# The memory's gate formed inside the last causal jobs, and another order of expert loads

## The chip, the cores and the metric

The kernel runs as one program on the 8 cores of one Trainium2 chip. Each core has TensorE (matmuls), VectorE, ScalarE, GpSimd and SyncE (here the only engine that issues DMAs). The metric is the device time in microseconds of the slowest core. The cores don't talk to each other: each computes all it needs, and gives out a quarter of one sequence.

## The reference

Two sequences of 1024 tokens with 128 channels go through two layers. What the change touches:

- Layer 0 attention: causal attention with 16 heads of 8 channels, and beside it a memory. Each token gives each head a write line and a read line (6 coordinates, normalised). A head's score at token t is the sum over earlier tokens s of 0.99^(t-s) times (read line of t paired with write line of s) squared. Then

```
gate = sigmoid(x @ memg_w + memg_b)
gated = (sigmoid(mem_score * mem_scale) * gate).mean(over heads)
out = (seq_out + gated * (x @ memv_w + memv_b)) @ out_w + out_b
```

- Expert layers: 8 experts, each with a first matrix 128x512, a gelu and a second matrix 512x128. They are used four times: layer 0 on all 16 token tiles, layer 0 on the 8 tiles of the core's own sequence, layer 1 (with a ninth, shared expert) on these 8 tiles, and layer 1 on the 2 tiles (a quarter of the sequence) that the core gives out.

Between them are another full attention, a windowed attention, and the attention of the quarter's queries.

## The kernel before

Tiles of 128 tokens lie on the partitions; `PLAN` is the order of the stages: experts on all tiles, causal attention, experts on the own sequence, full attention and experts (layer 1), windowed attention, quarter attention and experts.

An attention stage works in jobs of two heads; the causal one has 16 jobs (8 per sequence) of 9 chunks of scores, each 128x1024 with both heads side by side. `Mode.schedule()` writes out one list of events by hand: each event has a time counted in jobs and a rank, the list is sorted by them, and every engine walks through the same list and does its own part of each event, in that order. "scores", "values", "take" and "gather" are the products; "max" events (12 per job) find the rows' maxima of the next job, half a job ahead and more; "split" and "rows" bring them into the stacked queries through GpSimd, TensorE, ScalarE and a DMA (SyncE, L721); "norm" divides by the sums and writes the head outputs into `AO` (L1955, L1956). The maxima of the last job end at time 14.4, its rows are at 14.65. TensorE's results for scores, maxima, rows and memory go through a ring of three double banks ("slots").

The memory is worked on in the same list: "lines" steps on GpSimd form the lines and their products; "norms", "roots", "rnorms" normalise; for each of the 16 tiles "mem_write" (three transposes, then a scan on VectorE, L1935), "mem_read" (three transposes, one product, L1944) and "mem_sums" (three small matmuls, L1950) stand at times `MEM_START + MEM_STEP * (t + m / 3)`. The scores land in `score_in`, the gate's inputs in `gates`, the memory's values in `mem_tok`. `mem_taken` counts the steps that VectorE has finished, three per tile.

After the causal attention ScalarE's and VectorE's `memory_gate` form sigmoids, their product and mean (`gated`), `add_memory` adds `gated` times the values to `AO` tile by tile (L1991), and only then `ao_ready` lets TensorE's `out_proj` turn the outputs (L937), ScalarE copy them (L1559) and TensorE project them (L1353); VectorE adds the result to `X` (L1974). GpSimd has no work after the "gather" of job 13 until the full attention.

Expert loads: SyncE's `experts` issues, per expert e with buffer e % 2, the first matrices into `W1` (L643) once the former ones in that buffer are split (`w1_split`), and the second ones into `W2` (L647) once the expert that used that buffer is done (`y_done`). A wait holds up everything behind it in SyncE's program. VectorE's `prepare` splits `W1` into a high and a low part (`W1S`, L1799 and L1801). TensorE runs the up-projection of a block (L1025) and then the down-projection of the block before it (L1038). In the last stage there is one block of 256 tokens per expert, and `prepare(e + 2)` comes after the gelus of expert e and before the addition of its result (L1774).

Of the kernel before, what the change touches and what calls it, by code (L numbers as in the profile page):

```python
# [7 lines left out]
ALU = mybir.AluOpType  # L8
# [8 lines left out]
P = 128  # L17
# [101 lines left out]
LINE_STEPS = 12  # L119
MEM_START, MEM_STEP = 3.7, 0.73  # L120

# [3 lines left out]
class Mode:  # L125
# [58 lines left out]
    def schedule(self):  # L184
# [28 lines left out]
        if self.kind == "causal":  # L213
            for step in range(LINE_STEPS):
                put(step - 1 - self.lead, 2, "lines", step, 0)
            for at, what in ((2.4, "norms"), (2.5, "roots"), (2.7, "rnorms")):
                put(at, 2, what, 0, 0)
            for t in range(NT):
                for m, what in enumerate(("mem_write", "mem_read", "mem_sums")):
                    put(MEM_START + MEM_STEP * (t + m / 3), 0, what, t, 0)  # L220
# [25 lines left out]
def build(nc, d, out):  # L246
# [4 lines left out]
    with ExitStack() as ctx:  # L251
# [9 lines left out]
        def sem(name):  # L261
            return ctx.enter_context(nc.semaphore(name))
# [217 lines left out]
        mem_ready, mem_taken = sem("mem_ready"), sem("mem_taken")  # L480
        sig_in, sig_out = sem("sig_in"), sem("sig_out")

        x_final, out_stored = sem("x_final"), sem("out_stored")
# [133 lines left out]
        def _(sp):  # L617
# [11 lines left out]
            def experts(layer, tiles, since=0, until=None):  # L629

                w1, w2 = d[f"L{layer}_ffn_W1"], d[f"L{layer}_ffn_W2"]
                nblk = len(quads(tiles))
                last = EXPERTS + layer if until is None else until
                for e in range(since, last):
                    k = e % 2
                    if e < EXPERTS:
                        first, second = w1[e], w2[e]
                    else:
                        first, second = d["L1_ffn_rW1"], d["L1_ffn_rW2"]
                    if n.w[k]:  # L640

                        sp.wait_ge(w1_split[k], n.w[k])
                    sp.dma_start(W1[k][:, :], first).then_inc(w1_in[k], 16)  # L643
                    if n.w[k]:

                        sp.wait_ge(y_done, n.u + 2 + nblk * max(e - 1, 0))
                    sp.dma_start(W2[k][:, :, :], second.rearrange("(c p) o -> p c o", p=P)).then_inc(w2_in[k], 16)  # L647
                    n.w[k] += 1
                if last == EXPERTS + layer:
                    n.u += nblk * last  # L650
# [111 lines left out]
        def _(pool):  # L762
# [114 lines left out]
            def attention(mode):  # L877
# [7 lines left out]
                for what, j, _ in mode.schedule():  # L885
                    if what == "lines":
                        memory_step(j)
                    elif what == "split":

# [505 lines left out]
        def _(act):  # L1395
# [127 lines left out]
            def attention(mode):  # L1523

                H = mode.H
                for what, j, x in mode.schedule():
# [20 lines left out]
                    elif what == "roots":  # L1547

                        act.wait_ge(norm_in, 1)
                        act.activation(norm[:, :, :, :], norm[:, :, :, :], ACT.Sqrt).then_inc(norm_out, 1)  # L1550
                n.g += H * mode.jobs
                n.p += H * mode.jobs
                n.splits += mode.jobs

            def out_proj(mode):

                for quad in quads(mode.out_tiles):
# [4 lines left out]
                    act.sem_inc(aot_ready, 1)  # L1562

            def memory_gate():

                act.wait_ge(sig_in, 1)
                act.activation(gates[:, :, :], gates[:, :, :], ACT.Sigmoid).then_inc(sig_out, 1)

                act.wait_ge(sig_in, 2)
                act.activation(score_in[:, :, :], score_in[:, :, :], ACT.Sigmoid).then_inc(sig_out, 1)  # L1570

# [4 lines left out]
            for kind, arg in PLAN:  # L1576
# [4 lines left out]
                elif kind == "attn":  # L1581
                    norm_turn(arg.normed, with_experts=True)
                    project(arg)
                    attention(arg)
                    if arg is CAUSAL:
                        memory_gate()
                    out_proj(arg)
# [10 lines left out]
        def _(dve):  # L1598
            n = Count()

            def link(ins):

                n.step += 1
                ins.then_inc(dve_step, 1)
                dve.wait_ge(dve_step, n.step)
# [282 lines left out]
            def attention(mode):  # L1888
# [5 lines left out]
                for what, j, x in mode.schedule():  # L1894
# [10 lines left out]
                    elif what == "rnorms":  # L1905

                        dve.wait_ge(norm_out, 1)
                        dve.reciprocal(rnorm[:, :, :, :], norm[:, :, :, :]).then_inc(rnorm_ready, 1)
                    elif what == "max":

# [65 lines left out]

            def memory_gate():

                dve.wait_ge(mem_taken, 3 * NT)
                dve.sem_inc(sig_in, 1)  # L1980

                dve.wait_ge(sig_out, 2)
                link(dve.tensor_tensor(score_in[:, :, :], score_in[:, :, :], gates[:, :, :], ALU.mult))
                link(dve.tensor_reduce(gated[:, :], score_in[:, :, :], AX_X, ALU.add))
                link(dve.tensor_scalar(gated[:, :], gated[:, :], 1.0 / HEADS, None, ALU.mult))

            def add_memory():

                for t in range(NT):
                    a = heads_of(t, CAUSAL)  # L1990
                    ins = dve.scalar_tensor_tensor(a, memval[:, t, :].rearrange("p (h d) -> p h d", h=HEADS),  # L1991
                                                   gated[:, t:t + 1], a, ALU.mult, ALU.add)
                link(ins)
                dve.sem_inc(ao_ready, 1)

# [16 lines left out]
            for kind, arg in PLAN:  # L2012
# [12 lines left out]
                if arg is CAUSAL:  # L2025
                    memory_gate()
                    add_memory()
                out_proj(arg)
# [85 lines left out]
```

## Time and profile before

| | us |
|---|---|
| median of 3 runs | 1333.83 (1333.54 to 1337.43) |
| the profiled execution, its own time | 1335.24 |
| its slowest span, core 0 | 1333.4 |
| other cores' spans | 1327.0 to 1332.2 |
| busy on core 0: TensorE / VectorE / ScalarE / GpSimd | 1132.3 / 727.1 / 627.2 / 150.3 |

The span runs from the first to the last instruction of a core. Busy times are sums over single instructions; a busy TensorE is not one at its peak. On core 0 the stages lie about like this: experts on all tiles to 260 us, causal attention to 576, its output projection to 591, experts to 718, full attention to 943, experts to 1085, windowed attention to about 1180, quarter attention to 1279, the last experts to 1331. In the profile's terms PE is TensorE, PEld its weight loads, DVE VectorE, ACT ScalarE, POOL GpSimd, SPq SyncE's issues of DMAs. The chain of waits goes back from the last instruction to what released each step.

### The profile page before, as it was taken

To read this page: it belongs to the slowest core of one execution; us is meant where nothing else is said; L and a number is where in the kernel's file an instruction comes from. 1 tells how busy PE (TensorE), PEld (TensorE's weight loads), DVE (VectorE), ACT (ScalarE), POOL (GpSimd) and SP (SyncE) were. 2 spreads that over 40 slices of the span, in tenths; PEclk is the share of its full clock that TensorE was granted. 3 is DMA by queue.
4 is the path that set the end of the run, shared out by engine and by line. 5 is a ranking of instruction groups with operands and counts; after the bars stand their busy time and mean duration, and the time that the engine had idled before them with its cause. 6 is when DMAs were issued, how large, how long until landed. Compare 5 with 4: busy or idle time off the path is not lost.

```text
span 1333.4 us, 26545 instructions; the slowest of 8 cores (1327.0 to 1333.4 us)
## 1 busy us (share of the span) xinstructions
PE 1132.3 (85%) x11087; PEld 770.9 (58%) x11087; DVE 727.1 (55%) x1527; ACT 627.2 (47%) x862; POOL 150.3 (11%) x331
## 2 busy tenths in 40 slices
PE   4999999879799889959997499998799975963877
PEld 4999999634354444549995022222589953651457
DVE  5322222587888777655224788885432254535833
ACT  3434444436555555644443077777544431421752
POOL 4000000147631010000003000000000000100100
PEclk9999999879899999978998589999799997956979
DMA  6000000032111111000110311101011105103113
GB/s 145 19 17 16 17 25 1 4 39 32 18 26 27 27 25 16 14 22 25 32 41 2 37 25 14 26 1 33 9 32 33 40 5 156 42 1 93 34 48 99
DMA packets 46585, 44.01 MB, mean 33 GB/s; under 512 B 8865, under 2 KB 32514, under 8 KB 46466
## 3 DMA queue, kind: packets, MB, share of 16 engines
q1 hardware_dynamic: 46466, 42.32, 14.6%
q8 instruction: 88, 1.44, 0.4%
q14 instruction: 31, 0.25, 0.1%
HBM read 26.04 MB, written 5.44 MB: 24 GB/s over the span
## 4 chain that ended last, share of the span: by engine, by line
PE 63%; DVE 22%; ACT 4%; DMA 4%; SPq 4%; issue 3%; DVEq 0%; ACTq 0%
PE pO L1038 18%; PE banks L1025 15%; DVE negmax L1918 14%; PE pO L1240 7%; PE banks L1183 4%; PE banks L1205 4%; PE pO L1254 2%; SPq L672 2%; PE banks L1163 2%; PE pO L937 2%; DMA QS<-max_rows 1%; DVE XN L1634 1%; PE banks L966 1%; DVE W L1935 1%; PE pO L1136 1%
## 5 line engine op out<-in xcount | busy, mean ns | idle before, releaser
L1918 DVE TENSOR_REDUCE negmax<-banks 128x2 f32<-128x1024 f32 (+4 forms) x384 | 397.1, 1065 | 116.7 <-PE banks L1183 63.5
L1461 ACT ACTIVATE hidden<-banks,bias 128x512 f32<-128x512 f32 (+1 forms) x300 | 190.0, 662 | 260.9 <-PE banks L1025 260.7
L1038 PEld LDWEIGHTS pO<-W,hidden 128*128 128x128 f32 x2256 | 263.2, 192 | 4.8
L1038 PE MATMUL pO<-W,hidden 128*128 128x128 f32 x2256 | 264.1, 275 | 0.0
L1774 DVE SCALAR_TENSOR_TENSOR X<-pO,coef,X 128x128 f32<-128x128 f32 x282 | 79.9, 344 | 310.7 <-PE pO L1038 310.6
L1025 PE MATMUL banks<-XS,W1S 128*128 128x512 f32 (+1 forms) x900 | 221.4, 397 | 8.7 <-DVE W1S L1801 5.7
L1536 ACT ACTIVATE XN<-banks 128x1024 f32<-128x1024 f32 x160 | 163.4, 1026 | 90.4 <-PE banks L1163 53.8
L1025 PEld LDWEIGHTS banks<-XS,W1S 128*128 128x128 f32 x900 | 163.7, 197 | 41.8 <-DVE W1S L1801 6.8
L1183 PE MATMUL banks<-KS,QS 48*128 48x512 bf16 x704 | 134.5, 393 | 59.0 <-DVE negmax L1918 26.9
L1205 PE MATMUL banks<-QS,KS 51*128 51x512 bf16 (+3 forms) x768 | 122.0, 349 | 28.7 <-DVE negmax L1918 19.6
L1183 PEld LDWEIGHTS banks<-KS,QS 48*128 48x128 bf16 x704 | 33.5, 95 | 169.2 <-issue 98.8
L1536 ACT ACTIVATE PT<-banks 128x1024 f32<-128x1024 f32 x80 | 82.0, 1025 | 51.6 <-PE banks L1163 28.5
L1536 ACT ACTIVATE PT_more<-banks 128x1024 f32<-128x1024 f32 x80 | 82.1, 1026 | 45.5 <-PE banks L1163 27.6
L1240 PE MATMUL pO<-XN,VJ 128*32 128x256 f32 (+1 forms) x1472 | 102.3, 357 | 0.4 <-ACT XN L1536 0.3
L1163 PE MATMUL banks<-halves 64*128 64x128 bf16 (+3 forms) x1216 | 94.4, 236 | 0.0
L1205 PEld LDWEIGHTS banks<-QS,KS 51*128 51x128 bf16 x768 | 32.8, 95 | 85.1 <-DVE negmax L1918 41.2
L1163 PEld LDWEIGHTS banks<-halves 64*128 64x128 bf16 x1216 | 59.4, 100 | 22.2 <-issue 2.9
L1546 ACT ACTIVATE max_rows<-banks 48x128 bf16<-48x128 bf16 (+1 forms) x40 | 10.6, 264 | 101.8 <-PE banks L1305 101.8
L937 PE MATMUL pO<-const,XN 128*128 128x128 f32 x84 | 21.4, 410 | 41.6 <-DVE XN L1634 19.5
L812 POOL TENSOR_TENSOR X<-X,out_bias 128x2048 f32<-128x2048 f32 (+1 forms) x2 | 6.8, 3422 | 403.5 <-DVE XN L1634 403.5
L1240 PE MATMUL pO<-PT,VJ 128*32 128x256 f32 (+1 forms) x736 | 51.7, 360 | 0.0
L1240 PE MATMUL pO<-PT_more,VJ 128*32 128x256 f32 (+1 forms) x736 | 51.4, 358 | 0.0
(230 smaller groups left out, 1009.3 us busy)
## 6 DMA issues: line engine op xcount, KB each, us to landing
W<-in_L_ffn_W_dram SPq DMA_DIRECT2D x64, 256.0 KB, 3.2
k_stack_dram<-Kp SPq DMA_DIRECT2D x12, 272.0 KB, 3.6
KS<-k_stack_dram SPq DMA_DIRECT2D x28, 102.0 KB
KS<-Kp SPq DMA_DIRECT2D x52, 51.0 KB
QS<-Qp SPq DMA_DIRECT2D x50, 48.0 KB
KS<-Kp SPq DMA_DIRECT2D x52, 34.0 KB
QS<-Qp SPq DMA_DIRECT2D x50, 32.0 KB
q_stack_dram<-Qp SPq DMA_DIRECT2D x6, 256.0 KB, 3.3
```

The source lines that it names most:

```text
L672: sp.dma_start(into, rows).then_inc(stack_in[k], 16)
L937: ins = pe.transpose(bank[:, q * P:(q + 1) * P], a, ident)
L1025: ins = pe.matmul(pU[c][:, 0:w], W1S[k][wp][:, c * P:(c + 1) * P], XS[xp][:, blk, 0:w], start=(m == 0), stop=(m == 2))
L1038: ins = pe.matmul(y[:, r * P:(r + 1) * P], hidden[u % 2][:, c, r * P:(r + 1) * P], W2[k][:, c, :], start=(c == 0), stop=(c == FC - 1))
L1163: ins = pe.matmul(o[m], selected(hh, m), mask, start=False, stop=(m == 1), skip_group_check=True)
L1183: ins = pe.matmul(o[:, 0:w], Q[:, t * P:(t + 1) * P], K[:, WIN + at:WIN + at + w], start=True, stop=not last, skip_group_check=True)
L1205: ins = pe.matmul(o[:, x:x + count * P], K[:, WIN + kt * P:WIN + (kt + 1) * P], Q[:, q * P:(q + count) * P], start=(x == 0), stop=not caus ...
L1240: ins = pe.matmul(o, w, tiles, start=(c == 0 and m == 0), stop=(c == mode.H - 1), skip_group_check=True)
L1461: act.activation(hidden[u % 2][:, c, 0:w], pU[c][:, 0:w], ACT.Gelu, bias=bias1[k][:, c:c + 1]).then_inc(gelu_done, 1)
L1536: act.activation(PT[at % PT_RING], pair.rearrange("p h f -> p (h f)"), ACT.Exp, scale=SCALE).then_inc(exp_done, 1)
L1774: ins = dve.scalar_tensor_tensor(X[:, t, :], pO[u % 2][:, r * P:(r + 1) * P], coef[:, e, t:t + 1], X[:, t, :], ALU.mult, ALU.add)
L1918: dve.tensor_reduce(dst, src, AX_X, ALU.max, negate=True).then_inc(a_free, 1)
```

## The change

Three things are changed together.

- The list of events: a memory tile every 0.68 jobs instead of 0.73, and four new events for the causal stage: "gate_exp" at 14.6 (ScalarE: exp(-x) of the gate's inputs and of the scores, instead of two sigmoids after the stage), "gated" at 14.8 (VectorE: one over the product of the two sums 1 + exp(-x), then sum and mean over the heads), "scale_values" at 14.9 (GpSimd: the values of each of the 16 tiles times `gated`), "add_own" at 15.8 (VectorE: adds the scaled values of the first sequence, whose heads are jobs 0 to 7, in one operation).
- After the stage only `add_memory(1)`, the addition for the second sequence, is left ahead of `ao_ready`, which it signals itself.
- SyncE issues the first matrices of expert e+1 before the second matrices of expert e.

```diff
-MEM_START, MEM_STEP = 3.7, 0.73
+MEM_START, MEM_STEP = 3.7, 0.68
...
-            for at, what in ((2.4, "norms"), (2.5, "roots"), (2.7, "rnorms")):
+            for at, what in ((2.4, "norms"), (2.5, "roots"), (2.7, "rnorms"), (14.6, "gate_exp"), (14.8, "gated"),
+                             (14.9, "scale_values"), (15.8, "add_own")):
...
+                def load_first(e):
+
+                    k = e % 2
+                    if n.w[k]:
+
+                        sp.wait_ge(w1_split[k], n.w[k])
+                    n.w[k] += 1
+                    sp.dma_start(W1[k][:, :], w1[e] if e < EXPERTS else d["L1_ffn_rW1"]).then_inc(w1_in[k], 16)
+
+                def load_second(e):
+
+                    k = e % 2
+                    if n.w2[k]:
+
+                        sp.wait_ge(y_done, n.u + 2 + nblk * max(e - 1, 0))
+                    n.w2[k] += 1
+                    sp.dma_start(W2[k][:, :, :], (w2[e] if e < EXPERTS else d["L1_ffn_rW2"]).rearrange("(c p) o -> p c o", p=P))\
+                      .then_inc(w2_in[k], 16)
+
+                load_first(since)
                 for e in range(since, last):
...
+                    if e + 1 < last:
+                        load_first(e + 1)
+                    load_second(e)
...
+                    elif what == "scale_values":
+
+                        pool.wait_ge(gated_ready, 1)
+                        for t in range(NT):
+                            ins = pool.tensor_scalar(memval[:, t, :], memval[:, t, :], gated[:, t:t + 1], None, ALU.mult)
+                        ins.then_inc(values_scaled, 1)
...
+                    elif what == "gate_exp":
+
+                        act.wait_ge(sig_in, 1)
+                        act.activation(gates[:, :, :], gates[:, :, :], ACT.Exp, scale=-1.0).then_inc(sig_out, 1)
+
+                        act.wait_ge(mem_taken, 3 * NT)
+                        act.activation(score_in[:, :, :], score_in[:, :, :], ACT.Exp, scale=-1.0).then_inc(sig_out, 1)
...
+                    elif what == "gated":
+
+                        dve.wait_ge(sig_out, 2)
+                        link(dve.tensor_scalar(gates[:, :, :], gates[:, :, :], 1.0, None, ALU.add))
+                        link(dve.scalar_tensor_tensor(score_in[:, :, :], score_in[:, :, :], 1.0, gates[:, :, :], ALU.add, ALU.mult))
+                        link(dve.reciprocal(score_in[:, :, :], score_in[:, :, :]))
+                        link(dve.tensor_reduce(gated[:, :], score_in[:, :, :], AX_X, ALU.add))
+                        dve.tensor_scalar(gated[:, :], gated[:, :], 1.0 / HEADS, None, ALU.mult).then_inc(gated_ready, 1)
+                    elif what == "add_own":
+
+                        dve.wait_ge(o_free, n.o + 2 + HEADS // 2)
+                        link(add_memory(0))
...
+            def add_memory(b):
+
+                dve.wait_ge(values_scaled, 1)
+                mine = AO[:, :, b * HEADS:(b + 1) * HEADS, :].rearrange("p t h d -> p t (h d)")
+                return dve.tensor_tensor(mine, mine, memval[:, b * TB:(b + 1) * TB, :], ALU.add)
...
                 if arg is CAUSAL:
-                    memory_gate()
-                    add_memory()
+                    add_memory(1).then_inc(ao_ready, 1)
```

## Rows read from the trace of the kernel before

**Rows 1.** Spans of the cores: us, mean granted TensorE clock.

```profile
core 0: 1333.4 us, clock 0.914
...
core 4: 1332.2 us, clock 0.908
```

**Rows 2.** Windows: length; busy us of PE, PEld, DVE, ACT, POOL; clock; DMA share; GB/s.

```profile
400.00:540.00 140.00, 127.21 (x1735) 68.82 (x1734) 109.32 (x182) 76.42 (x85) 15.21 (x52) 1.00 0.16 23
...
555.00:573.00 18.00, 17.83 (x269) 9.38 (x265) 2.76 (x10) 14.83 (x16) 0.83 (x4) 1.00 0.21 61
```

**Rows 3.** Chain that ended last, after the causal attention: start, us, what.

```profile
575.39 0.30 DVE AO L1956
...
575.69 6.13 issue
```

**Rows 4.** Timeline, same place: start, us, engine, line, operation, idle before.

```profile
576.25 0.42 DVE L1983 TENSOR_TENSOR score_in<-score_in,gates 128x256 f32<-128x256 f32 x1 [0.57 <-ACT score_in L1570]
...
577.37 4.29 DVE L1991 SCALAR_TENSOR_TENSOR AO<-mem_tok,gated,AO 128x128 f32<-128x128 f32 x16
...
590.14 0.69 DVE L1974 TENSOR_TENSOR X<-banks,X 128x512 f32<-128x512 f32 x1 [0.20 <-PE banks L1353]
```

**Rows 5.** Single lines: count, ns min/median/max, first and last start.

```profile
L1801 DVE TENSOR_TENSOR W1S<-W,W1S x34: 691/692/694, 24.2 to 1324.5; 128x512 fp32r<-128x512 f32 x34
...
L1908 DVE RECIPROCAL rnorm<-norm x1: 3343/3343/3343, 343.8 to 343.8; 128x512 f32<-128x512 f32 x1
...
L874 POOL COPY VJ<-V x32: 288/289/787, 280.9 to 1270.5; 128x128 f32<-128x128 f32 x32
...
L810 POOL TENSOR_SCALAR LX<-X,mv,rstd x10: 791/792/862, 721.0 to 1195.8; 128x128 f32<-128x128 f32 x10
```

**Rows 6.** Windows, same columns: TensorE idle after the causal attention, then back at work.

```profile
576.00:578.00 2.00, 0.00 (x0) 0.00 (x0) 1.65 (x6) 0.22 (x1) 0.00 (x0) 0.65 0.00 0
...
586.00:588.00 2.00, 2.00 (x14) 1.83 (x13) 0.69 (x1) 1.48 (x2) 0.00 (x0) 0.79 0.00 0
```

**Rows 7.** Timeline of the last job's start; SyncE's issues of the jobs' rows.

```profile
557.51 0.27 ACT L1546 ACTIVATE max_rows<-banks 48x128 bf16<-48x128 bf16 x1 [0.40 <-PE banks L1305]
...
558.62 0.11 PEld L1205 LDWEIGHTS banks<-QS,KS 51*128 51x128 bf16 x4 [0.65 <-DVE W L1935]
...
560.59 0.54 PE L1315 MATMUL banks<-const,hidden 128*112 128x128 f32 x3
...
563.14 0.84 PE L1325 MATMUL banks<-const,W 112*128 112x16 f32 x6
...
294.24 1.56 SPq L721 DMA_DIRECT2D QS<-max_rows  x2
...
322.63 1.54 SPq L721 DMA_DIRECT2D QS<-max_rows  x2
...
431.46 1.55 SPq L721 DMA_DIRECT2D QS<-max_rows  x2
...
468.59 1.55 SPq L721 DMA_DIRECT2D QS<-max_rows  x2
```

**Rows 8.** Chain in the last expert stage; who waited for L643's loads.

```profile
1298.32 1.63 PE banks L1025 x12
...
1299.95 1.80 PE pO L1038 x16
...
1319.63 4.35 DMA W<-in_L_ffn_rW_dram
...
  DVE W1S L1799: 15.5, 6
```

**Rows 9.** TensorE's ups: core 0, expert 8; core 4, experts 2 and 8.

```profile
1325.21 1.69 PE L1025 MATMUL banks<-XS,W1S 128*128 128x256 f32 x12 [2.27 <-DVE W1S L1801]
...
1299.50 1.70 PE L1025 MATMUL banks<-XS,W1S 128*128 128x256 f32 x12
...
1323.94 1.69 PE L1025 MATMUL banks<-XS,W1S 128*128 128x256 f32 x12 [0.17 <-DVE W1S L1801]
```

More of the change, by code:

```diff
@@ L481, in build @@
         sig_in, sig_out = sem("sig_in"), sem("sig_out")
+        gated_ready, values_scaled = sem("gated_ready"), sem("values_scaled")
         x_final, out_stored = sem("x_final"), sem("out_stored")
@@ L633, in experts @@
                 last = EXPERTS + layer if until is None else until
-                for e in range(since, last):
+                def load_first(e):
                     k = e % 2
[L636 to L639, printed above, removed]
                     if n.w[k]:
                         sp.wait_ge(w1_split[k], n.w[k])
-                    sp.dma_start(W1[k][:, :], first).then_inc(w1_in[k], 16)
-                    if n.w[k]:
-                        sp.wait_ge(y_done, n.u + 2 + nblk * max(e - 1, 0))
-                    sp.dma_start(W2[k][:, :, :], second.rearrange("(c p) o -> p c o", p=P)).then_inc(w2_in[k], 16)
-                    n.w[k] += 1
+                    n.w[k] += 1
[3 more added lines that the diff above has]
+                    if n.w2[k]:
+                        sp.wait_ge(y_done, n.u + 2 + nblk * max(e - 1, 0))
+                    n.w2[k] += 1
+                    sp.dma_start(W2[k][:, :, :], (w2[e] if e < EXPERTS else d["L1_ffn_rW2"]).rearrange("(c p) o -> p c o", p=P))\
+                      .then_inc(w2_in[k], 16)
+                load_first(since)
+                for e in range(since, last):
+                    if e + 1 < last:
+                        load_first(e + 1)
+                    load_second(e)
                 if last == EXPERTS + layer:
@@ L1562, in out_proj @@
                     act.sem_inc(aot_ready, 1)
[L1564 to L1570, printed above, removed]
             bank = s_take()
@@ L1584, in _ @@
                     attention(arg)
-                    if arg is CAUSAL:
-                        memory_gate()
                     out_proj(arg)
@@ L1975, in out_proj @@
                 dve.wait_ge(v_free, n.v + 2)
[L1977 to L1994, printed above, removed]
+            def add_memory(b):
+                dve.wait_ge(values_scaled, 1)
+                mine = AO[:, :, b * HEADS:(b + 1) * HEADS, :].rearrange("p t h d -> p t (h d)")
+                return dve.tensor_tensor(mine, mine, memval[:, b * TB:(b + 1) * TB, :], ALU.add)
             def select_quarter():
@@ L2025, in _ @@
                 if arg is CAUSAL:
-                    memory_gate()
-                    add_memory()
+                    add_memory(1).then_inc(ao_ready, 1)
                 out_proj(arg)
```

## The prediction

> **What bounds the kernel now.** I read the spans of the cores first, then the chain of waits, then the timelines around the places that the diff touches. The profiled execution took 1335.24 us with a slowest span of 1333.4 us, so 1.8 us lie outside the span; the median of the three runs is 1333.83, 1.4 us below it. My sum starts from 1335.24, and the 1.4 come off at the end. The cores are unequal: core 0 is the slowest, core 4 only 1.2 us behind [rows 1]. No engine bounds the whole. In the dense causal jobs TensorE is busy 127 of 140 us and VectorE 109; in their tail, where no max is left, TensorE is busy 17.83 of 18 us and VectorE nearly idle [rows 2]. Two stretches stand out as waits. After the causal attention the last normalisation (L1956) starts at 575.39, and 6.13 us of the chain's "issue", a link it could not follow, lie between its end and TensorE's next work at 581.82 [rows 3]. The timeline fills them: product with the gate, reduction, scaling, and 16 additions in 4.29 us [rows 4]. And in the last expert stage (one block of tokens per expert) the chain goes through the landing of first matrices, up to 4.35 us, between an up (1.63) with its down (1.80) and the next [rows 8].
>
> **Part 1: the gate's chain.** Between the last normalisation and the first transpose one addition over 128x1024 is left, which signals directly. A two-input VectorE operation takes 0.42 us for 256 columns and 692 ns for 512 [rows 4, 5]; the slope carried to 1024 gives 1.23 us. With 0.03 to start and 0.05 to be seen, TensorE starts 1.3 us after 575.69 instead of 6.13: **4.8 us saved**. ScalarE's table load and sigmoids ended inside this gap and go with it.
>
> The clock could add to this. It is full until 1.5 us after TensorE went idle (575.06), then half, and full again only at about 587 [rows 6], so the transposes and part of the projections run at half. The new idle time is 1.95 us, and TensorE's work ahead of it is the same, so a fall at about 576.6 still lies inside it, and the rise follows the restart as before. I take nothing for it. If the clock stayed up, ScalarE's copies would pace the transposes (all turned and copied after 3.2 us) and the projections would take 0.9 us per quad, as eight records of a down-projection do [rows 8]: the last addition would end 6.8 us after the restart. Now it ends at 590.83, 9.0 after it [rows 4]: 2.2 us more.
>
> **Part 2: the work moved into the tail.** Event times count jobs; a job has 9 chunks. ScalarE's two exponentials come at 14.6, just ahead of the last job's rows (14.65), copied at 557.51 [rows 7]; call 557.2 T. The last memory sums come at 14.35 now, before it. From T to 575.69 were 18.5 us. Out of them go the last tile's two sets of transposes (0.5 each), a stall on its scan (0.3, half of the weight load's wait) and its sums (0.8): 2.1 us [rows 7]. But the last job's rows have less ahead of them: exponentials (up to 0.84), copy 0.27, two issues 1.44 and a landing of at most 1.8, together up to 4.4 us, while the scores that need them could start 3.3 us after T. I take 0.5 for this wait and 0.3 for ScalarE's lateness elsewhere; bounds 0 and 2.0. The stretch becomes 17.2 us, and the last normalisation's reciprocal is due at T + 16.6.
>
> VectorE's new gate chain: addition 0.3, addition with product 0.42, reciprocal, reduction 0.42, scaling 0.17. The reciprocal is dear: 3343 ns for 512 columns [rows 5], so 1.75 us for 256 (between 0.42, were it like the others, and 3.34). With the links 3.3 us, done at T + 4.2. VectorE is idle there; behind it is queued only the normalisation of job 14, for which nobody waits.
>
> GpSimd then scales 16 times 128x128. No row shows that operation. A copy of such a tile takes 289 ns, a TENSOR_SCALAR with two operations and two scalars 792 [rows 5]. One operation with one scalar should lie between; I take the mean, 0.54 us, since it does half of the second row's work: 8.6 us in all, done at T + 12.9. Nothing is behind it on GpSimd. The first half of the addition (1.23 us of VectorE, queued in front of the last normalisation) is over by T + 16.6 as long as a scaling takes less than 0.69 us. Cost nothing; with 0.79 each it is 1.5 us late, with 0.29 nothing. The Trainium skill (GPSIMD Engine Reference, Engine selection) has one-input elementwise operations on GpSimd at roughly line rate. By it the 16 would take about 5 us and be covered; the copy row agrees with it and the two-operation row does not.
>
> **Part 3: memory steps every 0.68 jobs instead of 0.73.** The tiles are still 16. What lay behind 14.4, where the maxima end, was tile 15 and the sums of tile 14, 1.3 tiles, and now lies in the dense jobs. The first two job intervals, without tiles, last 14.2 us in the mean, later ones with 1.37 tiles 18.6 [rows 7], so a tile costs about 3.2 us there, everything that goes with it included; TensorE's own part is 1.9. That makes 1.3 tiles cost 2.5 (if only TensorE's part counts) to 4.2; I take 3.3, for TensorE has few gaps left [rows 2]. The tail gets back the 2.1 of Part 2 and 0.8 for the other sums. So Parts 2 and 3 together: 3.3 + 0.5 + 0.3 - 2.1 - 0.8 = **1.2 us lost**. Bounds: 4 lost (all of the waits, 4.2 for the tiles, and the steps meeting the jobs badly) and 1.5 gained.
>
> **Part 4: the order of the loads.** First matrices of expert e+2 were queued on SyncE behind second matrices of e+1, which wait for the down of e-1; now they are behind those of e, one expert earlier. In dense stages nothing waits for W1: all 15.5 us of waits for it are six waits of the last stage [rows 8]. There an expert without waits takes TensorE 1.63 + 1.80 = 3.43 us [rows 8]. The loop for first matrices now spans 3 experts: issue of the second ones 0.43, landing up to 4.35, split 1.2, up and down 3.43, at most 9.4 us against 10.3. Second matrices have 5.06 us from release to use, and need up to 4.8. So TensorE is next. Core 0: the up of expert 2 starts at 1298.3; it, its down and the bias matmuls take 3.97 us, experts 3 to 7 17.15, and expert 8 starts at 1319.4 instead of 1325.21: 5.8 us. Core 4: 1299.50 + 3.97 + 17.15 = 1320.6 instead of 1323.94: 3.3 us [rows 8, 9]. At a stage's start the second matrices of expert 1 now wait for the split of expert 0, here 1287.4; they land by 1292 and are needed at 1299.8. In the other stages the same margin is over 10 us. Bounds for core 4: 0 and 3.5.
>
> **The sum.** Core 0: 4.8 - 1.2 + 5.8 = 9.4, a span of 1324.0. Core 4: 4.8 - 1.2 + 3.3 = 6.9, a span of 1325.3, the slowest now. The slowest span falls by 8.1: 1335.24 - 8.1 = 1327.1, and 1.4 less for the median: **1325.7**.
>
> **The rivals.** (A) GpSimd is late: at 0.79 us per scaling the half addition holds up the last normalisation by 1.5 us, 1327.2. For it: the only row of that opcode. Against: that row has two operations. (B) Another wait takes the place of the one for W1: 512 KB per 3.43 us instead of per 4.4 lengthens the landings, and second matrices have only 0.3 us to spare. Core 4 gains nothing, 1329. Against: the same two transfers run back to back today, and the longest of these landings, 4.35 us, still fits. (C) The clock stays up after the causal stage: 1323.5. Against: it fell 0.4 us before the new restart. (D) Slower: the denser memory steps lengthen every dense job, since each holds one of three slots until VectorE has emptied it. It decides at 0.75 us more per job over 11 jobs (even) and 1.1 (slower by 0.3%): 1338. For it: a tile costs 3.2 us in place of its own 1.9 [rows 7]. Against: a job gets a tenth of a tile more, 0.3 us. That the moved chain isn't off the end at all would need inputs that come late; they are ready 18 us early.
>
> **Numbers.** Forecast 0.52 (its own range 1323.5 to 1328), A 0.13, B 0.15, C 0.10, D 0.10. 0.3% is 4 us, about what a measurement can tell from no change. Faster: forecast, A, C and 0.09 of B, 0.84; within: 0.06 of B and half of D, 0.11; slower: half of D, 0.05. The range holds the forecast, A, C and most of B: 1321.5 to 1330.5.
>
> **What will show it.** Between the last L1956 and the first transpose of the outputs one TENSOR_TENSOR of 1.2 us and no table load, and the granted clock right after. GpSimd's 16 scalings: their mean against 0.54 and 0.69, and whether the half addition ends before the last reciprocal is due. The intervals between the issues of rows, against 18.6. In the last stage an up every 3.43 us and no wait for W. It is wrong if ups still come every 4.3 us, or if the dense jobs grow by over 0.7 us each.

## The result, and the profile after

The changed kernel takes 1327.97 us in the median of 8 runs, the kernel before 1337.97 in 8 runs beside it: a ratio of 0.9923, with a 95% interval of 0.9893 to 0.9952. It is faster by 0.5 to 1.1 per cent; forecast were 1325.7 us and, against the median of 1333.83 that was known, 0.9939. Run again later beside the kernel before, the ratio was 0.9941 (0.9923 to 0.9959). The profiled execution took 1327.11 us. The medians here are of all runs, while the ratios leave out executions in which cores of one die ran some per cent longer at a lower granted clock (2 of the changed kernel's 8).

Spans of the cores after, as in [rows 1]; core 4 is the slowest now:

```profile
core 0: 1321.4 us, clock 0.916
...
core 2: 1313.9 us, clock 0.919
...
core 4: 1325.3 us, clock 0.911
```

The chain that ended last on core 4, from the last job's rows to the output projection (start, us, what); it answers to [rows 3]:

```profile
565.06 0.30 ACT gates L1572
565.85 0.70 SPq L733
566.59 1.92 DMA QS<-max_rows
568.55 0.39 PE banks L1223 x2
...
582.88 0.30 DVE AO L1983
583.18 1.35 issue
584.53 0.64 PE pO L955 x4
```

The "issue" between the last normalisation and the first transpose has shrunk from 6.13 us to 1.35. On all 8 cores the distance from the start of that normalisation's reciprocal to the first transpose went from 6.72 to 1.94 or 1.95 us.

VectorE and GpSimd, core 4, same stretch (timeline; in brackets the idle time before and what ended it); it answers to [rows 4]:

```profile
565.70 0.29 DVE L1927 TENSOR_SCALAR gates<-gates 128x256 f32<-128x256 f32 x1 [1.78 <-ACT score_in L1575]
566.03 0.43 DVE L1928 SCALAR_TENSOR_TENSOR score_in<-score_in,gates 128x256 f32<-128x256 f32 x1
566.49 1.75 DVE L1929 RECIPROCAL score_in<-score_in 128x256 f32<-128x256 f32 x1
...
569.01 9.32 POOL L904 TENSOR_SCALAR mem_tok<-mem_tok,gated 128x128 f32<-128x128 f32 x16 [3.97 <-DVE gated L1931]
...
578.43 1.23 DVE L2008 TENSOR_TENSOR AO<-AO,mem_tok 128x1024 f32<-128x1024 f32 x1 [4.98 <-POOL mem_tok L904]
582.59 0.26 DVE L1982 RECIPROCAL rden<-pO 128x16 f32<-128x16 f32 x1 [2.94 <-PE pO L1272]
```

The scalings end at 578.33, the half addition at 579.66, and the last normalisation starts only at 582.59, when TensorE's gather is there. So GpSimd's chain is 2.9 us early.

TensorE's ups in the last stage, core 4 (timeline), against [rows 8, 9]:

```profile
1304.21 1.68 PE L1043 MATMUL banks<-XS,W1S 128*128 128x256 f32 x12
1305.73 1.95 PE L1056 MATMUL pO<-W,hidden 128*128 128x128 f32 x16
1307.43 1.68 PE L1043 MATMUL banks<-XS,W1S 128*128 128x256 f32 x12
1308.95 1.95 PE L1056 MATMUL pO<-W,hidden 128*128 128x128 f32 x16
1310.65 1.68 PE L1043 MATMUL banks<-XS,W1S 128*128 128x256 f32 x12
```

An up starts every 3.22 us, with no idle time in brackets; no wait of VectorE for W1 is left in the list of waits, which had 11.1 and 1.9 us of them on this core before.

Where the time went, by differences between rows of the two traces (us; a dip is explained below):

| stretch | before, 8 cores | after, 8 cores | difference of the means |
|---|---|---|---|
| start to the rows of job 3 | 341.9 to 343.7 | 341.2 to 344.3 | -0.1 |
| rows of job 3 to rows of job 15 | 213.7 (3 cores), 216.7 | 216.6 (6 cores), 218.1, 221.3 | +1.8 (+2.9 without dips) |
| rows of job 15 to the last normalisation | 17.6 | 17.0 | -0.6 |
| last normalisation to first transpose | 6.72 | 1.94 | -4.8 |
| first transpose to last addition to X | 9.0 to 9.2 | 8.2 to 9.5 | -0.6 |
| all that follows | 734.2 to 742.6 | 728.9 to 735.1 | -6.4 |
| of this, first up of the last stage to the end | 41.2 to 45.9 | 36.7 to 38.9 | -5.4 |
| span | 1329.6 in the mean | 1318.9 | -10.7 |

**The dips.** From job 3 on, the intervals between the rows of one causal job and the next are the same to some 0.03 us on all cores and in all profiles of kernels with the same list of events, but for jobs that are longer: most of these by 1.5 or 3 us, some by 0.8 to 2.3. In the two looked at closely the granted clock was at half for a while, though TensorE was busy. Windows over the same job, core 0 and core 4 of the changed kernel (length; busy us of PE, PEld, DVE, ACT, POOL; clock; DMA share; GB/s):

```profile
432.98:451.75 18.77, 16.39 (x226) 8.73 (x225) 14.84 (x26) 9.97 (x11) 1.12 (x5) 1.00 0.17 24
```

```profile
436.56:456.81 20.25, 17.89 (x226) 9.28 (x224) 14.82 (x26) 9.97 (x11) 1.12 (x5) 0.92 0.16 23
```

The same 226 matmuls, VectorE's time the same, the clock 0.92 instead of 1.00, and the job is 1.48 us longer. The kernel before has them too (one job of 21.69 us at clock 0.84 on core 1, 18.74 on core 0). Which core is slowest, and by how much, is decided by where they fall. So below I compare stretches on cores without a dip there, beside the ratios.

### The profile page after: what moved, and what is told of

It reads as the page before. It is cut to its first block, busy times and chain, and to the rows that moved or that the text cites. A ratio compares the mean times of both kernels' runs of the same rounds, so it can differ in the third digit from the quotient of the medians.

```text
span 1325.3 us, 26549 instructions; the slowest of 8 cores (1313.9 to 1325.3 us)
## 1 busy us (share of the span) xinstructions
PE 1132.7 (85%) x11087; PEld 768.9 (58%) x11087; DVE 733.9 (55%) x1515; ACT 625.6 (47%) x861; POOL 159.9 (12%) x347
## 4 chain that ended last, share of the span: by engine, by line
PE 65%; DVE 21%; ACT 4%; SPq 4%; DMA 3%; issue 3%; DVEq 0%; ACTq 0%
PE pO L1056 18%; PE banks L1043 15%; DVE negmax L1945 14%; PE pO L1258 8%; PE banks L1201 4%; PE banks L1223 4%; PE pO L1272 2%; PE banks L1181 2%; SPq L684 2%; PE pO L955 2%; DMA QS<-max_rows 1%; PE banks L1118 1%; DVE XN L1649 1%; PE banks L984 1%; ACT PT_more L1554 1%
```

## The experiments

### One part alone: the loads, the step, the gate

**The kernel before with the new order of loads only.**

```diff
+                load_first(since)
                 for e in range(since, last):
...
+                    if e + 1 < last:
+                        load_first(e + 1)
+                    load_second(e)
```

> Only the order of the expert loads, on the kernel before. Theory: the whole gain of the last stage comes from it. From the first up of the last stage to the end of the span the cores took 41.2 to 45.9 us before (median 43.4) and 36.7 to 38.9 in the changed kernel; here they take 36.7 to 38.9 too, ups come every 3.2 us from expert 3 on, VectorE waits for W at no up, and everything ahead of the last stage is as before. The slowest core loses about 5 us: ratio 0.996. Rival: the second matrices become the wait in place of the first ones, and part of the gain in the changed kernel came from stages that began at other times: then an up every 4 us or more, and a ratio of 0.998 or above.

Measured: ratio 0.9927 (0.9899 to 0.9955), where 0.996 was expected. From the first up of the last stage to the end 36.7 to 39.1 us instead of 41.2 to 45.9, ups every 3.2 us; the causal attention as before (6.72 and 17.6 us). The mechanism is confirmed in its place. The ratio, which goes by the slowest core, is a larger gain (9.8 us) than the 5.2 us that this stage shows in the mean. The span averaged over all cores and over the executions in the ratio fell by 5.0 us (1332.7 to 1327.7), so the stage is the gain of the loads; the rest shows in the slowest cores alone, and which those are the dips decide.

**The changed kernel with the former order of loads.**

> The changed kernel with the loads in their old order. Theory: normalisation to first transpose 1.94 us as in the changed kernel (6.72 before), dense jobs 216.6 us on undisturbed cores, projection of the outputs 8.3 us after the first transpose instead of 9.0; the last stage is as long as before (41 to 46 us from its first up). Ahead of the last stage 3.3 us are gained on undisturbed cores, ratio 0.9975. Rival: the dense jobs cost nothing and all of 4.8 + 0.8 + 0.6 = 6.2 us is gained: ratio 0.9954.

Measured: ratio 0.9997 (0.9965 to 1.0029); last normalisation to first transpose 1.94 us, rows of job 15 to it 17.0, dense jobs 216.6 without a dip. Expected was 0.9975, which the interval holds, and no difference as well. The last stage took 41.5 to 48.6 us (44.9 in the mean, against 43.5 in the kernel before with the same order of loads), where 41 to 46 were expected; that hides part of the gain. By its rows the gate's part saves 3.3 us (-4.8 + 2.9 - 0.6 - 0.8), and the span averaged over all cores fell by 2.3 us (1332.7 to 1330.4). The product of the two ratios, 0.9927 x 0.9997 = 0.9924, is that of the whole change, but they don't divide it well: by the spans of all cores the loads give 5.0 us and the gate's part 2.3.

**The kernel before with the denser memory steps only**, run twice on the same chip, some 40 minutes apart.

```diff
-MEM_START, MEM_STEP = 3.7, 0.73
+MEM_START, MEM_STEP = 3.7, 0.68
```

> Only the memory's step, 0.68 jobs instead of 0.73, on the kernel before; the gate is still formed after the causal stage. Theory: on a core whose granted clock stays full, the jobs from the rows of job 3 to the rows of job 15 take 216.6 us instead of 213.7 (2.9 more for 1.3 tiles), and from the rows of job 15 to the start of the last normalisation 16.1 to 16.5 instead of 17.6, as no exponentials are in the way. Together 1.5 to 2 us slower, ratio 1.001. Rival: the step costs nothing, since the median core takes 216.7 us before and 216.6 after; then the dense jobs without a fall of the clock take 213.7 here and the kernel is 1 us faster.

> The kernel before with the step of 0.68 alone, again, because the first time nearly all of its executions had a pair of cores with a lower clock (ratio 1.017). Theory (2.9 us more in the dense jobs, 0.6 us back in the tail): 2.3 us slower, ratio 1.002, undisturbed cores' rows of job 3 to last normalisation 233.6 us instead of 231.3. Rival: the denser steps do cost over 1 per cent by themselves, by more dips of the clock: ratio again over 1.01.

Measured: the first time 1.0166 (1.0133 to 1.0199), in 4 runs in each of which one or two pairs of cores had a mean clock of about 0.88 (7 of the 22 runs of the kernel before beside it had as low or lower a clock on some pair). In the traced one cores 0 and 1 were at 0.82 or less up to 425 us and took 223.4 us for the dense jobs. The second time the ratio was 1.0008 (0.9996 to 1.0020) in 10 runs. Both times, without dips, the dense jobs take 216.4 us, the tail 17.0, the gap 6.72. That is 2.0 us more than before (2.66 in the dense jobs less 0.63 in the tail), where 2.3 were expected; the second ratio holds it (1.0015), and refutes over 1 per cent. The rows without dips are the same in both, so the first ratio goes with the clock of those cores; the second set doesn't bear out that the step brings such a clock about. The first expectation had 16.1 to 16.5 us for the tail, since no exponentials stand in it: that was wrong, it takes 17.0 with or without them.

### The step and the engine of the scalings

**Step 0.73 kept, and one product on VectorE instead of 16 on GpSimd.**

```diff
-MEM_START, MEM_STEP = 3.7, 0.68
+MEM_START, MEM_STEP = 3.7, 0.73
...
-            for at, what in ((2.4, "norms"), (2.5, "roots"), (2.7, "rnorms"), (14.6, "gate_exp"), (14.8, "gated"),
-                             (14.9, "scale_values"), (15.8, "add_own")):
+            for at, what in ((2.4, "norms"), (2.5, "roots"), (2.7, "rnorms"), (15.2, "gate_exp"), (15.25, "gated"),
+                             (15.8, "add_own")):
...
-                        dve.tensor_scalar(gated[:, :], gated[:, :], 1.0 / HEADS, None, ALU.mult).then_inc(gated_ready, 1)
+                        link(dve.tensor_scalar(gated[:, :], gated[:, :], 1.0 / HEADS, None, ALU.mult))
+                        dve.tensor_tensor(memval, memval, bc(gated[:, :], DIM), ALU.mult).then_inc(values_scaled, 1)
```

> The changed kernel with the step back at 0.73, the gate's events at 15.2 and 15.25 behind the last memory sums, and the values scaled by one VectorE product over 128x2048 there instead of by GpSimd. Theory: the dense jobs are the cost of the step, so they take 213.7 us again; VectorE is idle in the tail, its chain (3.3 us, then 2.3 for the product and 1.2 for the half addition) ends before the last normalisation, and the tail takes 17.6 to 18.4 us. Against the changed kernel 2.9 us less in the jobs and 0.6 to 1.4 more in the tail: about 2 us faster, ratio to the kernel before 0.990 to 0.992. Rival: the gate must be early, or VectorE is late with it: then the last normalisation starts 2 us or more later than 17.6 us after the rows of job 15, and nothing is gained over the changed kernel.

Measured: 0.9927 (0.9885 to 0.9969); dense jobs 213.7 us without dips instead of 216.6, rows of job 15 to the last normalisation 17.7, gap 1.94. VectorE in its tail, core 3 (timeline):

```profile
569.18 2.29 DVE L1926 TENSOR_TENSOR mem_tok<-mem_tok,gated 128x2048 f32<-128x2048 f32 x1
571.57 1.23 DVE L2003 TENSOR_TENSOR AO<-AO,mem_tok 128x1024 f32<-128x1024 f32 x1
575.18 0.26 DVE L1977 RECIPROCAL rden<-pO 128x16 f32<-128x16 f32 x1 [2.38 <-PE pO L1266]
```

One product of 2.29 us does what takes GpSimd 9.3, and VectorE is idle 2.38 us behind it. The rows say 2.2 us better than the changed kernel; the ratios of the two, 0.9927 and 0.9923 from different sets of runs, can't tell them apart.

**The same times, but GpSimd's scalings**, at 15.3.

> The changed kernel with the former step of 0.73, which leaves the last sums at 15.1: exponentials at 15.2, gate at 15.25, GpSimd's scalings at 15.3. Asked: is the denser step needed, and by whom? Theory (GpSimd's 9.3 us are what needs the earlier gate; VectorE's product of 2.3 us does not): the gate's mean is ready 6.0 us before the last normalisation, as in the run with VectorE's product, the scalings end 3.3 us after it was due, the half addition 1.2 after that: last job's rows to last normalisation 22.3 us instead of 17.7, dense jobs 213.7, in sum 2 us slower than the changed kernel up to there (236.0 against 233.6). Rival: the scalings overlap with more than is seen here, 17.7 stays, and the version would be 2.2 us faster than the changed kernel.

Measured in one execution, of 1329.92 us: dense jobs 213.7 (216.7 with a dip), the last normalisation 22.4 us after the rows instead of 17.7. Core 2, VectorE and GpSimd (timeline):

```profile
571.56 9.30 POOL L904 TENSOR_SCALAR mem_tok<-mem_tok,gated 128x128 f32<-128x128 f32 x16 [13.03 <-DVE gated L1931]
```

```profile
580.97 1.23 DVE L2008 TENSOR_TENSOR AO<-AO,mem_tok 128x1024 f32<-128x1024 f32 x1 [9.51 <-POOL mem_tok L904]
582.23 0.26 DVE L1982 RECIPROCAL rden<-pO 128x16 f32<-128x16 f32 x1
```

The reciprocal starts the moment the half addition is over: GpSimd is on the path here. Up to that point this takes 236.1 us, the changed kernel 233.6 and VectorE's product 231.4: only with the scalings on GpSimd is the denser step worth its price.

**The scalings done twice** in the changed kernel, so that the memory's values get the gate's mean squared.

```diff
                         ins.then_inc(values_scaled, 1)
+                        pool.wait_ge(values_scaled, 1)
+                        for t in range(NT):
+                            ins = pool.tensor_scalar(memval[:, t, :], memval[:, t, :], gated[:, t:t + 1], None, ALU.mult)
+                        ins.then_inc(values_scaled, 1)
...
-                dve.wait_ge(values_scaled, 1)
+                dve.wait_ge(values_scaled, 2)
```

> The changed kernel with GpSimd's 16 scalings done twice (the memory's values are multiplied by the gate's mean twice, which changes what is added to the attention's output). It measures how much cover the scalings have. Theory: they cost nothing because they end 2.9 us early (done 578.3 us, half addition over by 579.7, last normalisation at 582.6): doubled, they end 9.3 us later at 587.7, the half addition queued in front of the last normalisation ends at 589, and the last normalisation slips by 6.4 us, and with it the whole kernel; TensorE is then idle for 8 us, and the projections run as slowly as in the kernel before (9.0 instead of 8.3): 7 us slower than the changed kernel. Rival: the last normalisation has another bound (TensorE's values), and the addition waits elsewhere: less than 3 us slower.

Measured: the last normalisation comes 23.5 us after the rows instead of 17.0, 6.5 later (6.4 expected). One run of 1340.12 us against 1333.63 in the median for the changed kernel on the same chip. The cover is 2.9 us, and of the 9.3 us added the other 6.4 count in full. (After the first transpose the stretch took 8.1 to 9.1 us, where 9.0 were expected.)

### The tail that gave back too little

**The exponentials behind the last job's rows** (14.7 instead of 14.6).

> The changed kernel with the exponentials at 14.7 instead of 14.6, so that ScalarE copies the last job's rows (14.65) ahead of them. Asked: why the tail gave back only 0.6 us where 1.3 were forecast. To be read on cores without a dip of the clock, from the rows of job 3 to the last normalisation, 233.6 us (216.6 + 17.0) in the changed kernel. Theory (the two exponentials, 0.61 us ahead of the copy, delay the rows, and TensorE waits 0.28 us for them): 233.3. Rival (the whole missing 0.7 us is this delay): 232.9. Rival 2 (ScalarE is late either way, since it does the exponentials somewhere in the tail): 233.6, no change. The gate's chain then runs 0.6 to 1 us later, and GpSimd's scalings still end 2 us before they are needed.

Measured: without dips 216.4 + 17.1 = 233.5 us against 216.6 + 17.0 = 233.6. The second rival holds: their place hardly matters. Nor do they themselves: the kernel with the denser steps alone, which has no exponentials there, takes 216.4 + 17.0 = 233.4. Windows over the tail of core 0, rows of job 15 to the last normalisation, before and then after:

```profile
557.51:575.12 17.61, 16.66 (x241) 8.99 (x239) 2.36 (x8) 14.60 (x16) 0.00 (x0) 1.00 0.21 62
```

```profile
559.07:576.07 17.00, 15.29 (x232) 7.87 (x228) 4.84 (x8) 13.22 (x16) 9.31 (x16) 1.00 0.16 48
```

TensorE has 1.37 us less to do, as it should (0.54 for transposes, 0.84 for sums, [rows 7]), but its idle time rises from 0.95 to 1.71. Where, the timeline of TensorE shows, after, core 0:

```profile
562.05 0.39 PE L1223 MATMUL banks<-QS,KS 51*128 51x512 bf16 x2 [0.28 <-DMA QS<-max_rows]
...
565.25 1.08 PE L1272 MATMUL pO<-const,OT 128*128 128x36 f32 x8 [0.63 <-ACT OT L1559]
```

then with the exponentials behind the rows, and in the second run of the denser steps alone, both on core 0:

```profile
564.80 1.08 PE L1272 MATMUL pO<-const,OT 128*128 128x36 f32 x8 [0.67 <-ACT OT L1559]
```

```profile
565.98 1.08 PE L1254 MATMUL pO<-const,OT 128*128 128x36 f32 x8 [0.63 <-ACT OT L1541]
```

Before, the gather of job 14 had no wait: the memory's sums (0.84 us) stood one chunk of scores ahead of it and covered ScalarE's copy `OT`. With the sums gone 0.63 us of them come back as a wait, with exponentials or without. The 0.28 for the rows does vanish when the rows go first, but the two stretches together take as long.

One removed operation was not in this stretch at all. The first set of transposes of the last tile ran just ahead of the rows; in its place TensorE now waits for GpSimd's parts of the rows. Core 0, before and then after:

```profile
556.77 0.54 PE L1315 MATMUL banks<-const,hidden 128*112 128x128 f32 x3
557.24 0.24 PE L1305 MATMUL banks<-masks,negparts 128*48 128x128 bf16 x1
```

```profile
558.60 0.24 PE L1323 MATMUL banks<-masks,negparts 128*48 128x128 bf16 x1 [0.31 <-POOL negparts L914]
```

### The clock after the attention

**Extra matmuls into a free bank ahead of TensorE's wait for the sum**: 8 of them in the changed kernel, 8 with step 0.73 and VectorE's product, 5 with these two. The changed kernel ran once more on the same chip as the first two.

```diff
+                    pe.wait_ge(v_free, n.v + 1)
+                    for i in range(8):
+                        pe.matmul(pV[n.v % 2][:, (i % 4) * P:(i % 4 + 1) * P], XN[:, i % NT, :], a["wo"], start=True, stop=True)
                     pe.wait_ge(ao_ready, 1)
```

> The changed kernel once more, as the measure for the three that run beside it on this chip. Expected against the kernel before: a ratio of 0.992, as measured (0.9923, 0.9893 to 0.9952); rows of the last job to last normalisation 17.0 us, last normalisation to first transpose 1.94, an up every 3.22 us in the last stage; dense jobs 216.6 us from rows 3 to rows 15 on every core whose clock did not dip there. If the gain was luck of the clock on one chip, the ratio is near 1 here.

> The changed kernel, and 8 matmuls of 128 columns that nothing needs (1.7 us at 0.21 each) on TensorE between the last gather and its wait for the attention's sum, so that its idle time of 2.05 us there shrinks to about 0.4. Theory of the clock (the granted clock falls 3.2 us after that idle time began and is halved for about 3.5 us because of it): the clock stays full, and first transpose to last addition to X takes 6.8 us instead of 8.3 (the price worked out in the prediction's rival C: 2.2 less than 9.0), the kernel 1.5 us less, ratio to the kernel before 0.991 where the changed one has 0.992. Rival 1: the fall has another cause (the causal stage's load before it): the clock falls all the same, the stretch stays at 8.3 us and nothing changes. Rival 2: the extra matmuls end later than the addition and push the transposes back by their excess, up to 1 us slower.

> The changed kernel with the former step of 0.73, the gate at 15.2 and 15.25, one product on VectorE over 128x2048 in place of GpSimd's 16 scalings, and the 8 extra matmuls. Theory (the denser steps cost 2.9 us in the dense jobs and give back 0.7 in the tail; GpSimd is not needed): 2.2 us less than the changed kernel, and 1.5 more with the clock's theory, so 3.7 in all: ratio to the kernel before 0.989 to 0.990, dense jobs 213.7 us, rows of the last job to last normalisation 17.7, on cores without a dip of the clock. Rival: the step's cost is an accident of which execution is looked at: the spans of undisturbed cores stand within 1 us of the changed kernel's.

> As the combination before (step 0.73, gate at 15.2, one product on VectorE, extra matmuls) with 5 extra matmuls instead of 8. 8 of them took 2.05 us and held up the first transpose by 0.6 us. 5 take 1.3 us and end when the addition does: last normalisation to first transpose 1.95 us again, first transpose to last addition to X 7.24 us as with 8, so 9.2 us in place of 10.2 in the changed kernel and 9.8 with 8. Theory: the clock stays full with 5 as well, ratio to the kernel before 0.990 to 0.991. Rival: 0.7 us without work are enough for the clock to fall, and the stretch takes 8.3 us, ratio 0.991 to 0.992.

The changed kernel, again: the tail (17.0 us) and the gap (1.94) are as expected. In the dense jobs no core was without a dip (217.7 to 220.9 us). In the last stage the ups came every 3.22 us only at full clock; on every core one to three steps took 3.4 to 3.74 us, and the stretch took 38.0 to 41.0 us. Two such steps on core 3 (windows, columns as above):

```profile
1308.42:1311.64 3.22, 3.22 (x32) 3.22 (x30) 1.71 (x5) 1.57 (x4) 0.00 (x0) 1.00 0.50 162
1315.19:1318.92 3.73, 3.73 (x30) 3.73 (x30) 1.71 (x5) 1.59 (x4) 0.00 (x0) 0.81 0.44 141
```

TensorE is busy throughout in both, at a granted clock of 0.81 in the second, so this is the clock and not a wait for matrices.

Windows after the restart, the changed kernel on core 0 (first transpose at 578.03) and with 8 extra matmuls on core 3 (at 584.12):

```profile
579.00:580.00 1.00, 1.00 (x6) 0.69 (x5) 0.00 (x0) 0.82 (x2) 0.00 (x0) 0.50 0.00 0
580.00:581.00 1.00, 1.00 (x7) 0.94 (x6) 0.00 (x0) 0.57 (x2) 0.00 (x0) 0.50 0.00 0
```

```profile
585.00:586.00 1.00, 0.75 (x6) 0.42 (x4) 0.00 (x0) 0.88 (x2) 0.00 (x0) 1.00 0.00 0
586.00:587.00 1.00, 0.94 (x9) 0.88 (x9) 0.00 (x0) 0.77 (x3) 0.00 (x0) 1.00 0.00 0
```

| | changed kernel, again | + 8 matmuls | + 8, step 0.73, VectorE | + 5, step 0.73, VectorE |
|---|---|---|---|---|
| ratio | 0.9941 (0.9923 to 0.9959) | 0.9934 (0.9910 to 0.9958) | 0.9913 (0.9893 to 0.9934) | 0.9917 (0.9900 to 0.9935) |
| median of the runs in the ratio, us | 1333.63 | 1333.28 | 1328.95 | 1325.35 (another chip) |
| cores whose clock stays full after the restart | 0 | 7 | 6 | 2 |
| last normalisation to first transpose | 1.94 | 2.53 (3.70 on one) | 2.53 (3.24, 3.49 on two) | 1.90 to 2.22 |
| first transpose to last addition to X | 8.3 (9.4, 8.6 on two cores) | 7.24 (7.71 on one) | 7.24 (7.7, 7.85 on two) | 7.3 on two cores, else 7.9 to 8.2 |

With 8 the clock stays full on 13 of 16 cores, and the stretch takes 7.24 us instead of 8.3 (6.8 expected), but the first transpose comes 0.6 later, as the second rival said; 0.45 us are left, which a ratio can't show. With 5 it fell all the same on 6 of 8 cores, as the rival said there. So work in the gap can keep the clock up, with 8 matmuls on most cores and with 5 on two. The 3.2 us from the start of the idle time to the fall, in the theory for 8, is core 4's value in the changed kernel; on six of its cores it is about 2.5.

The combination is the best of what was run on that chip, 4.7 us under the changed kernel in the median (3.7 expected); the intervals of the ratios overlap (0.9893 to 0.9934 and 0.9923 to 0.9959). Rows stand behind 2.7 us of it: 2.2 in dense jobs and tail (213.7 + 17.7 against 216.6 + 17.0) and the 0.45 above. The other 2 us are not placed.

## Why the prediction was right, and where its steps missed

**The whole.** The direction, the two places and the range hold. The slowest span fell by the 8.1 us forecast, to 1325.3 on core 4, the value and the core forecast; but this agreement is in part chance. Core 4 changed by +2.4 at the start, +4.6 in the dense jobs (dips), -0.6, -4.8, -0.5 and -8.0 behind them: terms that I had as 0, +2.5, -1.3, -4.8, 0 and -3.3. Core 0 fell by 12.0 instead of 9.4. In the mean of the cores it is 10.7, and the ratio says 10.3: the gain was under-forecast by 2 us, and dips on the slowest core hid this in the profiled execution.

**Part 1** holds: 4.78 us on every core, one addition of 1.22 us. I took nothing for the clock: I had put its fall at 0.4 us before the new restart, but on six of the eight cores it came 0.3 to 0.6 us after it, and the projection was 0.6 us shorter in the mean (0.8 on most cores). That this is due to the shorter gap is not shown: in the second run of the denser steps alone, with the old gap, the clock fell 1.5 to 3.4 us into the same idle time and the stretch took 8.0 us on three cores, 8.3 and 9.0 on two and 9.4 or 9.5 on three (8.7 in the mean). What places the fall stays open. The full clock of rival C did not occur without extra matmuls; its 2.2 us would have been 1.8, since the stretch then takes 7.24 us and not 6.8.

**Part 2, VectorE and GpSimd** holds: the reciprocal 1.75 us as scaled, the gate's chain 3.2 (3.3). A scaling took 0.58 us (9.32 for 16; single ones 0.61), forecast 0.54, under the 0.69 from which it would have counted: rival A is refuted, and the doubled scalings show the cover: 2.9 us, where the sum had 2.5. The Trainium skill (GPSIMD Engine Reference, Engine selection) has one-input elementwise work on GpSimd at roughly line rate, from which the prediction's estimate for the 16 was about 5 us; the trace does not agree: 9.3.

**Part 2, the tail** missed: 0.6 us given back instead of 1.3. The largest failed term is the 0.5 for the first set of transposes: it started at 556.77, before T, so it belongs to the dense jobs. Of the others, the second set (0.54) and the sums (0.84) went as forecast, and the stall was 0.17 us of TensorE's time instead of 0.3. The waits that came were 0.28 for the rows (0.5 allowed) and 0.63 for ScalarE (0.3 allowed): 0.91 instead of 0.8. The 0.63 is what the sums had covered; I had allowed for such a wait without seeing where it would be.

**Part 3** was too small: up to the rows of job 15 I had +2.5 (3.3 less the 0.8), or +2.0 with the 0.5 where it belongs; measured is +2.9, and +2.7 for the steps without exponentials ahead of the rows. So 1.3 tiles cost 2.7 + 0.8 + 0.5 = 4.0 us and not 3.3: near the upper end, 4.2, that the price of a whole tile gave. Windows of core 0 divide the 2.9:

```profile
343.66:557.51 213.85, 196.38 (x2679) 105.79 (x2681) 168.28 (x271) 119.43 (x134) 44.48 (x112) 0.99 0.16 22
```

```profile
342.46:559.07 216.61, 197.82 (x2692) 106.76 (x2692) 169.74 (x275) 119.99 (x136) 44.50 (x112) 0.99 0.16 21
```

In these records TensorE has 1.4 us more to do and stands idle 1.3 us longer: half of the difference is work and half waits. Parts 2 and 3 together lost 2.3 us, forecast 1.2, within the bounds; 0.7 of the missing 1.1 is the price of the tiles. Rival D (0.75 us more per job and above) is refuted: 2.9 over 12 intervals are 0.24 each in the mean, though single intervals changed by -1.3 to +1.3 us.

**Part 4** had the right mechanism and too small a size: -5.4 us in the mean, forecast 3.3 and 5.8 on two cores, measured 4.9 and 7.1 there. The term that was off is 3.43 us per expert, a sum of two durations, whose modelled ends overlap the next start; from start to start it is 3.22. Five such steps give 1.05 us, and the step from expert 2 to 3, 3.68 in place of 3.97, the other 0.3. On core 4 no wait of VectorE for first matrices is left, and on other cores at most 0.3 us at a time; TensorE waits for no matrices (rival B refuted).

## What to carry to other kernels

Price a removed operation by what TensorE would wait for without it, not by its duration: here 0.63 of 0.84 us came back as a wait. Where two stretches are priced apart, look up on which side of the cut each operation starts. Take a pipeline's pace from start to start, not from a sum of durations. Before giving slack work to GpSimd, look at what moving its inputs earlier costs the dense part: here one VectorE operation of 2.3 us in its own idle time made both the 9.3 us and the denser schedule unnecessary.

## What the runs showed of the hardware that was not expected

- Dense causal jobs repeat to 0.03 us, and what scatters is mostly single jobs of 1.5 or 3 us more at a granted clock of 0.92 or 0.84 in their mean. A comparison of whole kernels measures them too: one kernel had ratios of 1.017 and 1.001 in two sets of runs on one chip, with the same rows apart from them.
- The clock fell 1.5 us into TensorE's idle time of 6.8 us before (up to 3.4 us into it with the denser steps alone), and with 2.05 us of idle time it still fell, now mostly behind the restart; 2 us of work without a result in the gap kept it full on 13 of 16 cores.
- In the last expert stage the same matmuls took 3.73 us per expert instead of 3.22 at a granted clock of 0.81, with TensorE busy throughout.
- VectorE's reciprocal takes 1.75 us for 256 columns, where an addition with a product takes 0.43; GpSimd's scaling of a 128x128 tile takes 0.58 us, twice its copy [rows 5].
